# Four guesses, a turn, a sum and a reciprocal moved by a group in an eight-core recurrent attention kernel

### What is the reference?

```python
def focus(x, ...):                       # x: 8 x 256 x 128, 16 heads of 8
    q, kk, v = _ln(x, lna) @ Wq.T + bq, _ln(x, lnb) @ Wk.T, _ln(x, lnb) @ Wv.T + bv
    for i in range(3):                   # a scan with carry qcur, prev, attn, cw, temp, done
        qp, kp, vp = qcur @ lq_w.T + lq_b, k_full @ lk_w.T + lk_b, v_full @ lv_w.T + lv_b
        sq, sk = _ln(qp, lnc) * rsqrt(temp), _ln(kp, lnd)
        probs = softmax(sq @ sk.T / sqrt(8))      # keys within the window cw
        out = probs @ vp
        diff = mean(abs(out - prev))     # over all eight sequences
        ...                              # converged: keep the result; else qcur += out
    return attn @ Wo.T + bo

def ffn(x, m1, m2, mb, w1, w2, b2):      # one of 64 columns picked in each of 8 blocks
    mask = argmax((x @ m1) @ m2 + mb)
    return relu(x @ w1[mask]) @ w2[mask] + b2

xn = layernorm(x)
return x + focus(xn) * silu(ffn(xn))
```

### What was edited?

Four guesses (of key and query sets 4, 5 and 6 and of the queries of (1, 1)) stand a group later. The first turn of outputs, `t` 0, moves from behind the outputs at group 7 to behind the scores of group 8, and the squares and the sum of the queries of (1, 0), which use it, move a group later with it. The second sum of the gate, four matmuls at group 47, becomes two behind the outputs at group 46 and two at 47. The block that makes the gate's inverse (`gated`) moves from group 49 to group 50, where it stands behind the casts of the last queries, (1, 6).

```diff
-EARLY = {2: [("p", 7)], 3: [("pick", 1)], 4: [("kq", 2)], 7: [("kq", 3)], 12: [("t", 1)], ...
+EARLY = {2: [("p", 7)], 3: [("pick", 1)], 4: [("kq", 2)], 7: [("kq", 3)], 8: [("t", 0)], 12: [("t", 1)], ...
-LATE = {5: [("pick", 2)], 6: [("b", 0)], 7: [("t", 0)], 10: [("p", 8)], ...
+LATE = {5: [("pick", 2)], 6: [("b", 0)], 10: [("p", 8)], ...
-        45: [("h", 1)], 48: [("a", 0)], ...
+        45: [("h", 1)], 46: [("rh", 0)], 48: [("a", 0)], ...

 SQUARED, SUMMED, GUESSED, REFINED, WEIGHED = range(5)
-LEADS = {("kq", 3): (4, 3, 2, 2, 1), ("kq", 4): (5, 4, 4, 3, 2), ("kq", 5): (5, 4, 4, 3, 2), ("kq", 6): (5, 4, 4, 3, 2),
-         ("q", (1, 0)): (4, 3, 1, 1, 1), ("q", (1, 1)): (4, 3, 3, 2, 1)}
+LEADS = {("kq", 3): (4, 3, 2, 2, 1), ("kq", 4): (5, 4, 3, 3, 2), ("kq", 5): (5, 4, 3, 3, 2), ("kq", 6): (5, 4, 3, 3, 2),
+         ("q", (1, 0)): (3, 2, 1, 1, 1), ("q", (1, 1)): (4, 3, 2, 2, 1)}

-                if i == SLOT["s", 0] - 2:
+                if i == SLOT["s", 0] - 1:
                     gated()

                 before = [t for t in ORDER if SLOT[t] <= slot and ORDER.index(t) < ORDER.index(task)
-                          and window(SLOT[t]) == window(slot)]
+                          and window(SLOT[t]) == window(slot) and t[0] != "rh"]

-                if kind == "rs":
+                if kind in ("rh", "rs"):
                     pe.wait_ge(own_used, OWN_OF["h", 1] + 1)
-                    for f in range(FT):
+                    for f in range(0, FT // 2) if kind == "rh" else range(FT // 2, FT):
                         last = mm(bank[:, 0:T], w2_s[:, f * D:(f + 1) * D], hh[:, f, :], start=f == 0, stop=f == FT - 1)
```

More of the change, by code:

```diff
@@ L129 @@
 ENOUGH = 1.0 + 1e-4
-EARLY = {2: [("p", 7)], 3: [("pick", 1)], 4: [("kq", 2)], 7: [("kq", 3)], 12: [("t", 1)], 13: [("p", 9)], 16: [("q", (1, 1))], 17: [("p", 10)],
+EARLY = {2: [("p", 7)], 3: [("pick", 1)], 4: [("kq", 2)], 7: [("kq", 3)], 8: [("t", 0)], 12: [("t", 1)], 13: [("p", 9)], 16: [("q", (1, 1))], 17: [("p", 10)],
          20: [("t", 3)], 21: [("p", 11)], 24: [("t", 4)], 25: [("p", 12)], 28: [("t", 5)], 29: [("p", 13)],
@@ L135 @@
          46: [("q", (1, 5))], 47: [("rs", 0)], 50: [("q", (1, 6))], 51: [("s", 0)]}
-LATE = {5: [("pick", 2)], 6: [("b", 0)], 7: [("t", 0)], 10: [("p", 8)], 11: [("q", (1, 0))], 14: [("t", 2)], 18: [("kq", 4)],
+LATE = {5: [("pick", 2)], 6: [("b", 0)], 10: [("p", 8)], 11: [("q", (1, 0))], 14: [("t", 2)], 18: [("kq", 4)],
         22: [("q", (1, 2))], 23: [("x", 0)], 26: [("kq", 5)], 27: [("lr", 0)], 30: [("t", 6)], 31: [("lg", 0)],
         34: [("kq", 6)], 35: [("f", 0)], 38: [("t", 8)], 39: [("m", 0)], 42: [("t", 9)], 43: [("m", 1)], 44: [("t", 10)],
[1 row of a table removed]
[1 row of a table added]
         56: [("t", 13)], 58: [("t", 14)]}
@@ L176, in window @@
     return max([s for s in range(NS) if FIRST[s] + LAG <= i], default=0) if i < NG + LAG else NS
+assert window(SLOT["rh", 0]) == window(SLOT["rs", 0])
 class Steps:
@@ L2199, in consume @@
                     tokens(i)
-                else:
+                elif kind != "rh":
                     own_task(task)
```

### What does the profiler show before the change?

One profiled execution on the slowest core, in us unless ns is written; L12 is line 12 of the kernel. 1 busy time (PEld: TensorE's weight loads), 2 busy tenths in 40 slices (PEclk: granted clock), 3 DMA queues, 4 the chain that ended last, 5 costly groups with the idle time before them and its releaser, 6 DMA issues.

```text
span 167.2 us, 4252 instructions; the slowest of 8 cores (163.2 to 167.2 us)
## 1 busy us (share of the span) xinstructions
PE 135.3 (81%) x1622; PEld 63.9 (38%) x1622; DVE 94.5 (57%) x264; ACT 123.2 (74%) x175; POOL 70.9 (42%) x167
## 2 busy tenths in 40 slices
PE   7498789988877948977579996988989889868920
PEld 7482255435323323332234341334344444323410
DVE  6556956563875652567646557565645454663350
ACT  3135668998599667899298986789979997969600
POOL 3711567674144588034254157952531542101010
PEclk9959789999999995999999999699999999999985
DMA  6797001544641301344120422224724013023000
GB/s 104 195 291 250 5 22 50 157 94 136 179 129 36 90 4 39 90 125 125 51 80 0 127 65 62 65 64 138 182 68 120 8 34 95 0 69 87 11 0 16
DMA packets 22714, 14.49 MB, mean 87 GB/s; under 512 B 1693, under 2 KB 21725, under 8 KB 22686
## 3 DMA queue, kind: packets, MB, share of 16 engines
q1 hardware_dynamic: 22398, 13.87, 29.1%
q10 hardware_dynamic: 288, 0.28, 1.1%
HBM read 8.64 MB, written 5.51 MB: 85 GB/s over the span
## 4 chain that ended last, share of the span: by engine, by line
PE 52%; DVE 20%; ACT 11%; DMA 7%; issue 5%; POOL 1%; ACTq 0%; SPq 0%; DVEq 0%; POOLq 0%
PE f_pp L2617 31%; PE f_sc L2617 12%; ACT f_e_sb L2598 8%; PE f_pp L2713 5%; DMA f_layer_s<-in_layers 4%; PE f_pp L2707 2%; DMA f_kq_res<-f_q_scr 2%; DVE f_rden L2065 2%; PE f_pp L2668 1%; DVE f_r_new L2094 1%; DVE f_firsts L2073 1%; DVE f_kq_parts L2028 1%; DVE f_kq_parts L2026 1%; DMA f_q_scr<-f_q_parts 1%; DVE f_qk L1958 1%
## 5 line engine op out<-in xcount | busy, mean ns | idle before, releaser
L2598 ACT ACTIVATE f_e_sb<-f_sc 128x1024 f32<-128x1024 f32 x112 | 106.5, 1025 | 13.1 <-PE f_sc L2617 13.0
L2617 PE MATMUL f_pp<-f_e_sb,f_v_sb 128*32 128x256 f32 (+1 forms) x896 | 61.1, 392 | 1.4 <-issue 0.9
L2617 PEld LDWEIGHTS f_pp<-f_e_sb,f_v_sb 128*32 128x32 f32 (+1 forms) x896 | 22.6, 104 | 27.9 <-issue 10.7
L2617 PE MATMUL f_sc<-f_kq_res 32*128 32x256 f16 x448 | 22.8, 277 | 7.5 <-ACT f_e_sb L2598 6.9
L2617 PEld LDWEIGHTS f_sc<-f_kq_res 32*128 32x128 f16 x448 | 7.0, 93 | 27.3 <-issue 19.1
L2449 POOL TENSOR_TENSOR f_d_new<-f_o_new,f_firsts 128x256 f32<-128x256 f32 x5 | 3.6, 727 | 27.3 <-DVE f_o_new L2073 27.3
L2065 DVE RECIPROCAL f_rden<-f_pp 128x32 f32<-128x32 f32 (+1 forms) x15 | 5.2, 344 | 15.2 <-PE f_pp L2713 15.2
L2053 DVE COPY f_o_t<-f_pp 128x512 f32<-128x512 f32 (+1 forms) x15 | 9.8, 651 | 3.7 <-PE f_pp L2617 3.4
L2713 PE MATMUL f_pp<-f_mix_s,f_o_t 128*128 128x128 f32 x56 | 9.3, 286 | 2.5 <-DVE f_q_parts L2045 0.6
L2423 POOL TENSOR_TENSOR f_qk<-f_qk,f_r_new 128x256 f32<-128x256 f32 (+1 forms) x8 | 5.6, 703 | 10.8 <-DVE f_r_new L2096 10.5
L2617 PE MATMUL f_pp<-f_w_all,f_xt 128*128 128x512 f32 x16 | 9.0, 644 | 1.3 <-DVE f_r_new L2096 0.9
(11 more groups left out here) (190 smaller groups left out, 201.2 us busy)
## 6 DMA issues: line engine op xcount, KB each, us to landing
f_kq_res<-f_q_scr SPq DMA_DIRECT2D x12, 256.0 KB, 3.2
f_q_scr<-f_q_parts SPq DMA_DIRECT2D x16, 128.0 KB, 1.9
f_q_scr<-f_kq_parts SPq DMA_DIRECT2D x12, 128.0 KB, 2.0
f_k_scr<-f_kq_parts SPq DMA_DIRECT2D x6, 256.0 KB, 2.5
f_kq_res<-f_k_scr SPq DMA_DIRECT2D x4, 256.0 KB, 3.4
f_row_s<-in_rows SPq DMA_DIRECT2D x1, 608.0 KB
f_xt<-in_x_t SPq DMA_DIRECT2D x1, 384.0 KB, 8.3
f_x_sb<-in_x_rows SPq DMA_DIRECT2D x1, 384.0 KB, 8.7
```

What stands on the lines that cost most here:

```text
L2598: act.activation(e_sb[:, n % EUNITS, :].rearrange("p (a x) -> p a x", a=UNIT), sc[:, ring(UNIT * n):ring(UNIT * n) + UNIT, :], ACT.Exp, sc ...
L2617: return pe.matmul(out_, l, r, start=start, stop=stop)
```

### How long did it take before?

| | us |
|---|---|
| median of 3 runs (lowest, highest) | 169.02 (168.56, 169.03) |
| the profiled execution's own time | 169.26 |
| its span, slowest core (all cores) | 167.2 (163.2 to 167.2) |
| PE busy | 135.3 (81%) |
| ACT busy | 123.2 (74%) |
| DVE busy | 94.5 (57%) |
| POOL busy | 70.9 (42%) |
| PE's share of the chain that ended last | 52% |
| DVE's and ACT's share of it | 20%, 11% |

### Faster or slower?

New time over old: 0.9725, so faster.

The changed kernel takes 164.04 us (median of 4 runs, 163.34 to 165.06), the kernel before 168.85 us beside it: a ratio of 0.9725 (0.9651 to 0.9799), 4.8 us between the medians. Ratios and their 95% intervals are of fast runs alone, the medians of all runs, so a ratio can differ a little from the quotient of the medians.

A forecast was written before the change was run, and what follows sets the result against it. TensorE nearly continuous mid-kernel, ScalarE's exponentials the second limit. Guesses 4.1, first turn 0.5 and reciprocal 1.8 us sum to 6.4; less a third, about 4.4 us: predicted 164.6 us, range 162.5 to 167.3.

The forecast's parts named there:

- The first turn: Turn behind the next scores, moved a group later: gives back up to its 0.52 us wait for the casts, counted 0.5 us.
- the largest term: Four guesses a group later: TensorE's idle time before three score groups shrinks by 1.5, 1.5 and 1.1 us, 4.1 us.
- The first stall: TensorE's 2.59 us idle before scores, released by an exponential behind a guess awaiting its variance: 1.5 us counted as gained.
- the normed queries of (1, 1): Needed by their turn behind the scores after the 2.59 us wait; the reason only 1.5 us of it was counted.
- The second stall: TensorE's 1.55 us idle before scores, released by an exponential behind a late guess: 1.5 us counted as gained.
- The third stall: TensorE's 1.12 us idle before scores, released by an exponential behind a late guess: 1.1 us counted as gained.
- The reciprocal: At the end, the gate's 1.75 us on VectorE delays the last queries' cast and memory trip; last groups move up 1.8 us.
- The halved sum: Halving the gate's second sum moves no work off TensorE: 0.
- The discount: A third of 6.4 us lost to later keys and queries and TensorE's next wait, leaving about 4.4 us.

### Why the prediction came out right in the time and wrong in the parts

**The main cause.** Four of ScalarE's guesses stand a group later. This alone took the kernel from 168.46 to 164.31 us; everything else of the change without it gave 168.47. The prediction named them as the largest term, 4.1 us ahead of its discount, and 4.15 us were measured, but not made of what it had counted.

**What the term was made of.** The prediction counted only idle time of TensorE that goes away, and it had no term for the clock: this is the step that failed. About half of the 4.15 us is the clock. Filling TensorE's idle times of the old schedule with unused products, and moving nothing, kept the clock full on all cores from 22 to 150 us and took the kernel from 168.97 to 166.45 us (ratio 0.9894, 0.9812 to 0.9976). With the gaps filled in both schedules the time is 166.45 and 164.12 us, so 2.3 us are the schedule's, all parts of the change together. Cut into stages, from VectorE's copy of one step's outputs to its copy of the next, the guesses' part of that is 0.7 + 1.3 = 2.0 us (10.9 to 10.2 us from step 3 to 4, 9.2 to 7.9 from step 4 to 5).

**The first stall, TensorE's 2.59 us before the scores of group 16, counted as 1.5 us.** The stage that holds it (step 2 to 3) did shrink by 1.5 us, from 11.5 to 10.0, but for another reason: with the 2.59 us gap filled with unused products and the stall left as it was, it shrank to 10.0 us too, on every core. Before the change, seven of eight cores fell to half clock at that gap. The shorter stall, 0.59 us, gave 0.7 us, one stage later. It met two waits: 0.81 us for the normed queries of (1, 1), which the prediction had named, and then VectorE, which waits 1.09 us for GpSimd's squares ahead of the copy that the turn of set 4 needs, 0.81 us more for TensorE. Cutting the stall does not bring GpSimd's squares forward: they start 8.8 us behind the copy of the step before with the stall whole and 9.0 us behind it with the stall cut.

**The second stall, 1.55 us before the scores of group 24, counted as 1.5 us.** Nearly right: 1.3 us at full clock (9.2 to 7.9 us from step 4 to 5).

**The third stall, 1.12 us before the scores of group 32, counted as 1.1 us.** This step failed at full clock: with the gaps filled, the stage (step 6 to 7) takes 11.3 us with either schedule. The scores no longer wait, but the turn behind them waits 1.18 us for VectorE to have read the shared bank. One wait took the other's place.

**The first turn, moved a group later and counted as 0.5 us.** Its stage became 0.3 us shorter and the next one 0.2 us longer: 0.1 us in the end.

**The reciprocal, counted as 1.8 us.** Too high. With the reciprocal alone moved, the two stages it touches shrank by 0.3 and 0.6 us and the kernel took 167.91 against 168.46 us, a ratio of 0.9976 (0.9933 to 1.0019) that does not exclude no change, but does exclude 1.8 us. The last queries are in fact cast ahead of it. The step that failed is the path: the prediction had the reciprocal delay the queries' transfer, but TensorE's wait for the transfer was at most 0.45 us on any core, and so could not give back 1.8. What the reciprocal held up before was the shared PSUM bank, by way of the casts behind it, and TensorE waited 1.47 us for it ahead of a product of the gate:

```profile
147.65 0.70 PE L2617 MATMUL f_pp<-f_xt,f_row_s 128*128 128x256 f32 x2 [1.47 <-DVE f_q_parts L2045]
```

That wait is gone. The reciprocal still takes 1.75 us, and the outputs behind the gate's next block now wait 0.84 us for it: 0.6 us are left of the 1.47, and the transfer's wait is gone besides.

**The halved sum, counted as 0.** Nearly: the stage with its two early products is 9.1 instead of 8.8 us, and with the reciprocal alone it stays at 8.8; 0.2 us dearer.

**The discount.** The prediction took a third off its 6.4 us for waits that would follow, and put what is left at 4.4 us, where the sum gives 4.3. The schedule kept 2.3 of them, so nearly two thirds were lost where a third was allowed for, about 2 us more than forecast; the clock, which was not in the sum, gave about 2 us. That 164.6 us was close to 164.04 is luck: two errors cancelled, the schedule's gains counted too high and the clock left out.

**What the page said of the clock.** The clue was in the profile before: its clock row, in slices of 4.2 us, had two of 5 and 6 tenths in the middle, from 62.7 and from 104.5 us, and the products behind the 2.59 us wait took 0.62 instead of 0.40 us.

```profile
PEclk9959789999999995999999999699999999999985
```

The Trainium skill, TensorE: Matmul & The Clock Gate, section "HAM oscillation — how this bites in real kernels", tells that waits between bursts of matmuls can put TensorE back to the half rate over and over. The traces agree: half clock stands at the gaps of 2.59, 1.95 and 1.12 us, and goes when they are filled. The same page, section "Part 1: The HAM clock gate (the "warmup" mystery)", says that the gate's rate is either half or full; the windows of this case that lie within one state read 0.50 or 1.00.

**What stays open.** The stages are read from one profiled execution of each kernel. How the 4.15 us of the guesses divide is known to about 1.4 us either way, since the interval of the run with filled gaps is 0.4 to 3.2 us; that both parts are there is shown by the stages. Why the same gap brings the fall on one core and not on another stays open, and so does what filling the start of the program would bring.

### What carries over to other kernels?

Where TensorE is nearly continuous, price a stall twice: its own length, and the time that the work behind it loses if the clock falls; the second is read from the granted clock core by core, and an experiment that fills the gap with unused products separates the two. The length of a stall is only worth what the next wait leaves of it, so follow the shortened chain to the next thing it meets (here a shared bank still being read, and a reduction ahead of a copy). And a metric that takes the slowest of eight cores pays for a rare loss on any core, and then no longer for that loss but for the next unevenness, here a start that goes with half clock of its own.

### What did the runs show of the hardware?

The same gap does not bring the same clock on every core. Of eight cores of the kernel before, all with a gap of 2.59 us in the same place, seven fell to half clock at it and one did not. Shorter gaps did it too, and the shorter one not on fewer cores: six of the eight fell at the gap of 1.95 us and all eight at the one of 1.12 us. In the changed kernel three of eight cores fell at about 77 us behind the gap of 1.95 us, and four at about 98 us behind one of 1.18 us. Core 1 of the changed kernel, TensorE:

```profile
75.52 0.44 PE L2710 MATMUL f_pp<-f_mix_s,f_q_n 128*128 128x128 f32 x2 [1.94 <-DVE f_o_t L2056]
75.89 0.40 PE L2620 MATMUL f_sc<-f_kq_res 32*128 32x256 f16 x8
76.22 1.65 PE L2620 MATMUL f_pp<-f_e_sb,f_v_sb 128*16 128x256 f32 x16
77.80 0.69 PE L2725 MATMUL f_pp<-f_mix_s,f_xn 128*128 128x128 f32 x2
78.42 0.61 PE L2620 MATMUL f_sc<-f_kq_res 32*128 32x256 f16 x8
```

Here the fall comes 1.0 us behind the gap, in the middle of busy work, so the products that lie next to the gap look innocent. On other cores it starts earlier: before the change it began, core by core, between 0.7 us ahead of the end of the 2.59 us gap and 1.5 us behind it. The two windows of 2 us behind the gap, from 76 to 80 us, read 0.63 and 0.51 on core 1 of the changed kernel, and its stage took 1.2 us more (9.1 against 7.9). The falls made equal programs unequal: the stage from step 2 to 3 spread over 2.6 us before and under 0.1 us once the gap was filled. Early falls go with a late start too: in the profiled executions of all eight kernels the copy of the first step's outputs started at 33.2 to 34.9 us on the 45 cores with no half clock before 22 us, and at 35.5 to 37.4 us on the 19 with some.
